# Moving the shared expert's first product of four batches into the last two turns of the second cross attention

## The edit

`shared_h` (the first product) and the relu behind it become functions of the file. TensorE does batches 0 and 1 in turn 7 behind that turn's attention product, and batches 2 and 3 in turn 8 behind the last logits, into the two banks `kq_ps` and `xy_ps`, which nothing else uses by then; ScalarE does their relu at the end of its part of the same turns. In the block of `route` two batches remain ahead of the ranks (4 and 5) and two behind the counts (6 and 7). The buffer `shT` moves to the end of the region, out of reach of the attention's buffers; its semaphores are made in `cross1`.

```diff
--- before.py
+++ after.py
@@ -1232,6 +1232,28 @@
 
 
 
+def shared_h(pe, m, b, bank):
+
+    _, h_full, h_ready = m["shared"]
+    w = ffn1_buffers(m)
+    if b >= 2:
+        pe.wait_ge(h_ready, b - 1)
+    for i in range(KD):
+        for k in range(KD):
+            ins = pe.matmul(bank[:, i * S:(i + 1) * S], w["sw1"][:, k, i * P:(i + 1) * P],
+                            w["x3T"][:, k, b * S:(b + 1) * S], start=(k == 0), stop=(k == KD - 1))
+    ins.then_inc(h_full, 1)
+
+
+def shared_relu(act, m, b, bank):
+
+    shT, h_full, h_ready = m["shared"]
+    act.wait_ge(h_full, b + 1)
+    for i in range(KD):
+        ins = act.activation(shT[:, b, i, :], bank[:, i * S:(i + 1) * S], ACT.Relu, bias=ffn1_buffers(m)["sb1"][:, i:i + 1])
+    ins.then_inc(h_ready, 1)
+
+
 def route(nc, a, m, which):
 
 
@@ -1253,20 +1275,12 @@
     if which == 1:
         w = ffn1_buffers(m)
         sw1, sw2, sb1, x3T, cs = w["sw1"], w["sw2"], w["sb1"], w["x3T"], w["carve"]
-        shT, b2, cwT = cs.take(P, B, KD, S), cs.take(E1 + 1, D), cs.take(E1 + 1, NT, P)
-        assert cs.at <= m["W1WORDS"] - 1400
-        h_full, h_ready, cw_full, cwT_ready, y_full, y_added, b2_in = (m["sem"]("s1_" + t) for t in (
-            "h_full", "h_ready", "cw_full", "cwT_ready", "y_full", "y_added", "b2_in"))
+        shT, h_full, h_ready = m["shared"]
+        b2, cwT = cs.take(E1 + 1, D), cs.take(E1 + 1, NT, P)
+        assert cs.at <= m["shared_at"]
+        cw_full, cwT_ready, y_full, y_added, b2_in = (m["sem"]("s1_" + t) for t in (
+            "cw_full", "cwT_ready", "y_full", "y_added", "b2_in"))
         ps, x = m["psum"], m["x"]
-
-    def shared_h(pe, b):
-        if b >= 2:
-            pe.wait_ge(h_ready, b - 1)
-        for i in range(KD):
-            for k in range(KD):
-                ins = pe.matmul(ps[2 + b % 2][:, i * S:(i + 1) * S], sw1[:, k, i * P:(i + 1) * P],
-                                x3T[:, k, b * S:(b + 1) * S], start=(k == 0), stop=(k == KD - 1))
-        ins.then_inc(h_full, 1)
 
     with nc.Block(no_gpsimd_drain=True) as block:
         if which == 1:
@@ -1277,15 +1291,15 @@
         @block.tensor
         def _(pe):
             if which == 1:
-                for b in range(4):
-                    shared_h(pe, b)
+                for b in (4, 5):
+                    shared_h(pe, m, b, ps[2 + b % 2])
             pe_ranks(pe, r, m, nth, *last, ranks)
             for t in range(NT):
                 ins = pe.matmul(counts[:, 0:E], m["ones"][:, :], r["ohb"][:, t, :], start=(t == 0), stop=(t == NT - 1))
             ins.then_inc(r["rank_ready"], 1)
             if which == 1:
-                for b in range(4, B):
-                    shared_h(pe, b)
+                for b in (6, 7):
+                    shared_h(pe, m, b, ps[2 + b % 2])
                 pe.wait_ge(r["slots_ready"], nth + 1)
                 for j in range(4):
                     for t in range(4):
@@ -1339,12 +1353,8 @@
             @block.scalar
             def _(act):
                 act_exp(act, r, nth, last[1] - last[0])
-                for b in range(B):
-                    act.wait_ge(h_full, b + 1)
-                    for i in range(KD):
-                        ins = act.activation(shT[:, b, i, :], ps[2 + b % 2][:, i * S:(i + 1) * S], ACT.Relu,
-                                             bias=sb1[:, i:i + 1])
-                    ins.then_inc(h_ready, 1)
+                for b in range(4, B):
+                    shared_relu(act, m, b, ps[2 + b % 2])
                 for j in range(4):
                     act.wait_ge(cw_full, j + 1)
                     act.copy(cwT[:, 4 * j:4 * j + 4, :].rearrange("p t s -> p (t s)"), ps[4 + j][0:E1 + 1, :])\
@@ -1707,6 +1717,10 @@
 
     w = ffn1_buffers(m)
     sw1, sw2, sb1, x3T, cv = w["sw1"], w["sw2"], w["sb1"], w["x3T"], w["carve"]
+    at = cv.at
+    cv.at = m["shared_at"] = m["W1WORDS"] - 1400 - B * KD * S
+    m["shared"] = cv.take(P, B, KD, S), m["sem"]("s1_h_full"), m["sem"]("s1_h_ready")
+    cv.at, cv.words = at, m["shared_at"]
     got = Carve(m["r"], m["RW"]).take(P, NT, D)
     wq, wk, wv, rw, bqk, bv, rb, ctxT = (v for v, _ in cross1_weights(m))
     bqs, xn, xnT, n3 = cv.take(P, KD), cv.take(P, QT, D), cv.take(P, KD, S), cv.take(P, QT, D)
@@ -1782,6 +1796,12 @@
                     ins = pe.matmul(o_ps[q][:, 0:D + 1], tile(pT[:, kt], q), v[:, kt, :],
                                     start=(kt == 0), stop=(kt == QT - 1))
             ins.then_inc(att_job, 1)
+        if b >= B - 1:
+            if b == B - 1:
+                pe.wait_ge(w_in, 48)
+                pe.wait_ge(kvq_act, 3 * B)
+            for i in range(2):
+                shared_h(pe, m, 2 * (b - B + 1) + i, (kq_ps, xy_ps)[i])
         if first:
             ge(pe, kvq_act, 3 * f + 2)
             product(pe, kq_ps, S, lambda i, k: tile(wq[:, k], i), lambda i, k: xnT[:, k, :], KD).then_inc(kvq_job, 1)
@@ -1819,6 +1839,10 @@
                 ins = act.activation(qT[:, i, :], kq_ps[:, i * S:(i + 1) * S], ACT.Identity, bias=bqs[:, i:i + 1],
                                      scale=D ** -0.5)
             ins.then_inc(kvq_act, 1)
+        if b >= B - 1:
+            act.wait_ge(w_in, 48)
+            for i in range(2):
+                shared_relu(act, m, 2 * (b - B + 1) + i, (kq_ps, xy_ps)[i])
 
     def dve_turn(dve, b, par, first, second, third):
         f, t = b + 1, b - 1
```

## The computation

```python
x = x + _L1_xattn_ref(_layernorm(x), ctx_768, ...)       # 8 batches of 256 rows
...
def _L1_ffn_ref(x, ...):                                 # E = 15 experts, H = 256, K = 3
    shared = jax.nn.relu(xt @ sW1 + sb1) @ sW2 + sb2     # "first product" is xt @ sW1
    logits = xt @ router_W + router_b
    probs = jax.nn.softmax(logits / T, axis=-1)
    top_p, top_i = jax.lax.top_k(probs, K)
    cw = jnp.zeros((n, E)).at[jnp.arange(n)[:, None], top_i].set(top_p)
    h = jax.nn.relu(jnp.einsum('nd,edh->neh', xt, eW1) + eb1)
    ye = jnp.einsum('neh,ehd->ned', h, eW2) + eb2
    routed = jnp.einsum('ned,ne->nd', ye, cw)
    return shared + routed
x = x + _L1_ffn_ref(x, ...)
```

## The kernel as it stood

| | |
|---|---|
| time, median of 3 | 1108.76 us |
| the profiled execution's own time | 1110.85 us |
| its span | 1109.1 us |
| TensorE busy | 946.8 us (85%) |
| VectorE, ScalarE, GpSimd busy | 579.0, 443.2, 346.0 us |
| mean granted TensorE clock | 0.915 of full speed |
| `cross1` | about 757 to 886 us |
| block of `route(which=1)` | 886.3 to about 933 us |
| `moe(which=1)`, first transposes | 937.2 us |

### Its profile

How to read it: one execution, slowest core, us unless ns; L and a number is a source line. 1 busy time by engine, 2 the same in 40 slices (tenths; PEclk the granted TensorE clock), 3 DMA queues, 4 the chain that set the end, 5 groups by cost and what they waited for, 6 DMA issues and landing times. The chain is left out here.

```text
span 1109.1 us, 23452 instructions
## 1 busy us (share of the span) xinstructions
PE 946.8 (85%) x7994; PEld 801.8 (72%) x7995; DVE 579.0 (52%) x1689; ACT 443.2 (40%) x1000; POOL 346.0 (31%) x368
## 2 busy tenths in 40 slices
PE   7999999977888869988839999997899597999990
PEld 5677777756787758877728999995777474888870
DVE  2555555655778867788630000002588551555555
ACT  2555445532777757777511111111333130333320
POOL 2122111001444445445830111110136560344440
PEclk9999999989899888989758999997999798999995
DMA  7098999105343352344129555504333121343428
GB/s 228 9 325 292 414 427 425 62 6 133 93 119 110 102 135 73 110 101 134 60 63 336 175 181 189 185 15 141 132 131 119 76 97 35 116 127 122 127 95 311
DMA packets 80241, 170.06 MB, mean 153 GB/s; under 512 B 10400, under 2 KB 55856, under 8 KB 74000
## 3 DMA queue, kind: packets, MB, share of 16 engines
q1 hardware_dynamic: 63616, 91.05, 26.6%
q0 software_dynamic: 13632, 73.37, 17.2%
q10 hardware_dynamic: 2896, 4.35, 1.2%
HBM read 83.85 MB, written 84.89 MB: 152 GB/s over the span
## 5 line engine op out<-in xcount | busy, mean ns | idle before, releaser
L1536 POOL DMA_INDIRECT ys<-r_all,to x85 | 81.7, 962 | 271.0 <-DVE r_all L1499 161.9
L1458 PE MATMUL bank<-w_all,r_all 128*128 x616 | 146.9, 380 | 0.0
L916 ACT ACTIVATE r_all<-bank,r_all 128x256 f32<-128x256 f32 x256 | 108.8, 482 | 64.4 <-DVE r_all L967 62.9
L1458 PEld LDWEIGHTS bank<-w_all,r_all 128*128 128x128 f32 x616 | 110.6, 190 | 12.0 <-issue 0.4
L1499 DVE COPY r_all<-bank 128x256 f32<-128x256 f32 x23 | 9.8, 425 | 163.9 <-PE bank L1458 163.9
L807 PE MATMUL bank<-ident,r_all 128*128 128x128 f32 x512 | 90.4, 305 | 4.3 <-issue 4.3
L1424 PE MATMUL bank<-r_all,w_all 128*128 128x128 f32 x736 | 88.9, 281 | 5.0 <-DMA w_all<-in_w 5.0
L967 DVE TENSOR_REDUCE r_all<-bank 128x2 f32<-128x512 f32 x128 | 86.3, 681 | 11.4 <-PE bank L797 10.8
L1424 PEld LDWEIGHTS bank<-r_all,w_all 128*128 128x128 f32 x736 | 87.0, 197 | 5.4 <-issue 5.4
L973 POOL TENSOR_TENSOR r_all<-r_all 128x512 f16<-128x512 f32 x64 | 76.0, 1189 | 40.8 <-ACT r_all L923 40.8
L923 ACT COPY r_all<-bank 128x512 f32<-128x512 f32 x128 | 76.0, 594 | 22.6 <-PE bank L807 21.8
(11 more groups left out here) (199 smaller groups left out, 1796.5 us busy)
## 6 DMA issues: line engine op xcount, KB each, us to landing
zs<-z_all POOLq DMA_DIRECT2D x15, 2304.0 KB, 21.6
w_all<-in_w SPq DMA_DIRECT2D x31, 1024.0 KB, 5.0
zs<-z_all POOLq DMA_DIRECT2D x8, 2112.0 KB, 17.3
r_all<-zs SPq DMA_DIRECT2D x62, 144.0 KB, 2.1
w_all<-in_ew SPq DMA_DIRECT2D x12, 640.0 KB, 5.3
w_all<-k_parts SPq DMA_DIRECT2D x16, 384.0 KB, 5.2
q_parts<-w_all SPq DMA_DIRECT2D x24, 128.0 KB, 2.4
k_parts<-w_all SPq DMA_DIRECT2D x8, 384.0 KB, 2.6
```

The lines of the kernel that those rows point to most:

```text
L916: ins = act.activation(p[:, h % 2, q, :], s_ps[h % 2][:, q * S:(q + 1) * S], ACT.Exp, bias=nmax[:, h % 2, q:q + 1])
L1458: ins = pe.matmul(y_ps[p][:, 0:D], hT[:, p, i, :], w2[:, bass.ds(e * (MK * D) + i * D, D)], start=(i == 0), stop=(i == MK - 1))
L1536: pool.indirect_dma_start(ys, bass.IndirectOffsetOnAxis(m["to"][:, j:j + 1], 0), y[:, u, :], None).then_inc(y_out[u], 16)
```

## Forecast, written ahead of the run

TensorE was taken to bound the stage from the block start to the second product's end. 6.9 us gained there less 3 us net delay of the block start gave 3.9 us saved: 1104.9 us, between 1102.0 and 1107.6.

## On the chip

New time over old: 0.995, so faster.

The changed kernel takes 1102.59 us (median of four runs, 1101.7 to 1106.02) against 1108.78 us for the kernel before: a ratio of 0.995, 95% interval 0.9929 to 0.997, so 0.3% to 0.7% faster. The execution that was profiled took 1106.02 us against 1110.85 us, and its span is 1104.2 us against 1109.1 us.

What follows compares the result with a forecast made beforehand.

Steps and rivals of the forecast that it cites:

- TensorE bounds the stage: After the second cross attention, from 886.3 us: TensorE busy almost without a gap until the second product's end at 932.
- the ranks start 3.5 us earlier: In the block: two batches fewer ahead of the ranks, so ranks, slots, scatters and VectorE's row chain start some 3.5 us earlier.
- batches 0 and 1 cost nothing: Turn 7, between the attention product (over by about 872) and the transposes at 877.9: they fit into 6.7 us of idle TensorE.
- batches 2 and 3 take about 4.5 us, partly warmed up: Turn 8, behind the last logit product: between 3.5 us at full clock and 6.9 us at half, about 4.5 us.
- TensorE is the last at the end of the second cross attention: At the block's end: VectorE waited 3.3 us for TensorE's sequencer, the last to get there.
- part of the batches hides in 4.4 us of idle time: Between turn 8 and the next block: TensorE's idle time takes up part of batches 2 and 3; net delay 3 us.
- the second product starts 6.9 us earlier but for the delay: In the block: two batches fewer ahead of the ranks and two behind bring the second product forward some 6.9 us.
- the four batches ahead of the ranks take 8.9 us: At the block's start in the kernel before: four batches of the first shared product, 8.9 us, the first part at low clock.
- nothing is given back later: From the expert stage on: the 3.9 us saved stay, as that stage only starts when the second product is through.
- The way to a slower kernel: Turn 8: batches 2 and 3 wholly at half clock (6.9 us), idle time undiminished, relu on top; 1109.5 us; slower 0.05.

## Review

### Why the prediction came out right, and the two sizes in it that were off

The forecast was 1104.9 us (1102.0 to 1107.6); the kernel took 1102.59 us, near the lower end of that range. The main cause of the gain: on the way from the second cross attention to the experts TensorE's own queue sets the end, and the change takes four of eight batches of the first product out of it, two into idle time where they cost nothing and two to a place where about half of their time was idle anyway. From turn 8's transposes to the expert stage the traces have 59.29 us before and 53.85 us after, 5.44 us less. With two batches moved into turn 7 alone it was 3.40 us less (1104.81 us for the kernel), with two moved into turn 8 alone 2.01 us less.

- That TensorE bounds the stage: right but for 0.36 us. From the ranks to the expert stage it is 41.8 us with four batches behind the ranks, 40.0 with three and 38.3 with two. With two batches moved into turn 7 alone, the ranks, and the chain of slots and row numbers behind them, start 1.43 us earlier than in the changed kernel, and the stage is still 2.04 us longer, because two more batches are in TensorE's queue. The 0.36 us are a wait for VectorE's choice of experts ahead of the ranks, which the forecast left out: with two batches there, TensorE is done first, so taking out more of them would gain nothing there (not run).
- That the ranks start 3.5 us earlier, less the delay of 3 us: they start 15.52 us after the transposes instead of 17.52, 2.0 us earlier. What hangs on VectorE's row chain was not priced. The chain ended at 905.14 us, and VectorE's first addition, which stands behind it, at 905.87 us; the third batch of the second product, which waits for that addition, began at 906.82 us. Under 1 us was to spare.
- That batches 0 and 1 cost nothing: right. They ran from 871.6 to 875.3 us, and the transposes behind them waited another 3.2 us for VectorE.
- That batches 2 and 3 take about 4.5 us, partly warmed up: wrong. They took 6.40 us, as the granted clock stayed at 0.50 for most of them, in spite of the small products of turn 8 ahead of them.
- That TensorE is the last at the end of the second cross attention, as VectorE waits 3.3 us for its sequencer, and that part of the batches hides in 4.4 us of idle time, for a net delay of 3 us: the delay was 3.05 us, but by luck, through errors that cancel. More work had to hide and more of it did: the idle time ahead of the block shrank from 4.41 to 1.24 us. And it was not TensorE for which the others waited. Before the change GpSimd came last, at 886.1 us, TensorE at 882.0. GpSimd came 8.2 us after the transposes, and its scatters stand at the same distance from them in every trace, with or without the added products; so TensorE's time up to there is free: with a single batch in turn 8, 3.76 us of work delayed the block by 0.48 us. Work beyond it sets the start itself. In the changed kernel that is the last relu, which ends at 889.60 us, with the block at 889.96; with the products and no relu, TensorE's last record ended 0.41 us ahead of the block.
- That the second product starts 6.9 us earlier but for the delay: this term was too small. From the block's start to the expert stage it got 8.49 us shorter. The sum counted the batches at the full clock and left out that the block would find the clock up. Before, its first 4 us ran at 0.50; after, it had 1.00 from the first record. With batches 2 and 3 computed in turn 8 and thrown away, the same block went from 47.47 to 45.55 us, and 16 records from 5.83 to 3.69 us: 1.92 us for the clock alone. The Trainium skill, "TensorE: Matmul & The Clock Gate", Part 1, says that the default state is throttled and activity releases it; the trace agrees, with 0.50 over the idle gap of the kernel before and 1.00 at the block's start behind 6.40 us of matmuls.
- That the four batches ahead of the ranks take 8.9 us: that is the row of their weight loads; the matmuls took 9.26 us and the ranks began 9.10 us after the block's start. The sum did not use it.
- That nothing is given back later: right. From the first transposes of the expert stage to the end it is 171.9 us before and after.

So the sum should have read 8.49 - 3.05 = 5.44 us and not 6.9 - 3 = 3.9 us: the first term lacked 1.9 us for the clock, less 0.4 us for the wait for VectorE. The medians show 6.2 us (by the interval of the ratio 3.3 to 7.9 us), which agrees with 5.44 us; the 0.8 us between them is within what runs differ by. The way to a slower kernel that was named (low clock throughout, the idle time undiminished, the relu on top) met its first and third condition nearly in full: 6.40 us and a relu that adds 0.8 us. It failed on the second, as TensorE's idle time shrank while it waited for GpSimd, and on the clock that the block got in return.

Two things stay open. No kernel was run in which GpSimd comes to the end of the second cross attention sooner; in the kernel before, VectorE was next to last at 883.2 us, so up to 2.9 us may lie there (an estimate from these two arrivals), and with two batches in turn 8 nothing, as the relu comes later anyway. The move of the relu's buffer to the end of the region wasn't run by itself; the stage of every kernel that has it came out as forecast without any cost for it, to within 0.3 us, but for the one with the discarded products.

### What to carry to other kernels

Price matmuls that are moved ahead of a block boundary by three separate sizes: what they take at the clock granted there, how much of it falls in time in which another engine holds the boundary anyway (here GpSimd, until 8.2 us after the transposes), and at which clock the work behind the boundary then starts. The last was worth 1.92 us here, more than a batch at full clock (1.73 us), and is missed by counting matmuls. Look up which engine arrives last at the boundary, in the events that end the block: here the waits named TensorE's sequencer, and GpSimd was the last. And move the consumer's last step (here a relu of 0.84 us) with a view to the boundary, since it sets the block's start once TensorE's idle time is used up.

### What the runs showed of the hardware that wasn't expected

- The clock stayed at 0.50 from 878 to 886 us though TensorE was busy for 6.84 of those 8 us; two batches that take 3.62 us at full clock took 6.40, 6.48 and 6.21 us in three kernels. A single batch in that place (3.76 us) left the block's first 16 records at 5.58 us, two batches left them at 3.69 us: the second batch bought the clock.
- Computing two batches for nothing ahead of the block cost the stage next to nothing: 55.54 us against 55.89 us without them, or 56.0 to 56.2 us by an estimate without what was particular to that execution (0.48 us for a clock that was up at the start of turn 8, perhaps 0.19 us in the batches themselves). TensorE's idle time ahead of the block went from 4.42 to 0.41 us, and the clock gave back 1.92 us.
- GpSimd's sequencer came to the end of the second cross attention at 886.1 us, ahead of the last six of its scatters, which started from 886.54 to 892.97 us. So an engine can hold a boundary with work that it hands out, and still be running that work behind it.
